# Ten tiles of gathered source rows issued row by row from the sync engine, and indirect transfers without a bound

**Profiler page.** The page is one execution under the profiler, slowest core; times in us unless marked ns, Lnnn a source line. Parts: engine busy times, 40 slices in busy tenths (PEclk is TensorE's granted clock), DMA queues, the critical chain, the costliest instruction groups (busy, mean ns, idle before and its releaser), DMA issues.

```text
span 1345.8 us, 16629 instructions
## 1 busy us (share of the span) xinstructions
PE 766.5 (57%) x3665; PEld 513.9 (38%) x3665; DVE 1086.6 (81%) x3835; ACT 797.8 (59%) x2074; POOL 1017.5 (76%) x1004
## 2 busy tenths in 40 slices
PE   1867001111222222232209999999999999998930
PEld 0433000000111111121106667677767767765630
DVE  8999899999999999999985666666666666665650
ACT  0001677777787777777785555555555556554650
POOL 6787777777777777777776777777777777777775
PEclk9998555555666666666659999999999999999975
DMA  5322999999999999999973333333344333433221
GB/s 214 125 66 76 346 388 371 361 381 369 356 375 369 381 341 351 358 344 351 344 290 93 96 101 106 110 108 109 109 114 115 114 113 115 116 112 110 90 95 64
DMA packets 85708, 287.58 MB, mean 214 GB/s; under 512 B 27598, under 2 KB 42641, under 8 KB 60776
## 3 DMA queue, kind: packets, MB, share of 16 engines
q1 hardware_dynamic: 30056, 116.45, 25.6%
q10 hardware_dynamic: 14368, 102.81, 18.4%
q0 software_dynamic: 41184, 67.26, 17.0%
HBM read 168.44 MB, written 128.85 MB: 221 GB/s over the span
## 4 chain that ended last, share of the span: by engine, by line
DVE 46%; PE 37%; DMA 8%; POOL 4%; issue 2%; ACT 2%; ACTq 0%; POOLq 0%; DVEq 0%
PE ps L831 20%; DVE bst L646 16%; DVE xy L623 14%; PE ps L803 6%; PE ps L792 6%; DMA out_dram<-xd,rix 4%; DVE mv L639 3%; DVE oh_hi L607 3%; DVE oh_lo L605 3%; PE ps L816 2%; POOL out_dram L389 2%; PE ps L825 2%; DMA xy<-in_x_dram 2%; ACT xy L435 2%; DMA out_dram<-xy 2%
## 5 line engine op out<-in xcount | busy, mean ns | idle before, releaser
L435 ACT ACTIVATE xy<-xy,nmr,rstd 128x256 f32<-128x256 f32 (+1 forms) x783 | 404.2, 587 | 159.8 <-DVE nmr L631 159.8
L379 POOL DMA_INDIRECT look<-degree_root_table,tix x396 | 394.5, 996 | 120.6 <-issue 120.0
L792 PE MATMUL ps<-xs,match 128*1 128x256 f32 x394 | 124.3, 398 | 468.0 <-ACT xs L476 372.3
L831 PE MATMUL ps<-w_sb,ab 128*128 128x256 f32 x1584 | 390.3, 402 | 0.0
L831 PEld LDWEIGHTS ps<-w_sb,ab 128*128 128x128 f32 x1584 | 308.5, 200 | 66.8 <-issue 24.8
L646 DVE BATCH_NORM_STATS2 bst<-xy 128x6 f32<-128x256 f32 (+1 forms) x783 | 262.6, 412 | 0.0
L360 POOL DMA_INDIRECT xs<-in_x_dram,rix x198 | 205.4, 1037 | 60.4 <-issue 57.7
L389 POOL DMA_INDIRECT out_dram<-xd,rix x198 | 199.1, 1006 | 65.0 <-issue 56.7
L370 POOL DMA_INDIRECT xd<-in_x_dram,rix x198 | 202.5, 1023 | 60.3 <-issue 60.3
L623 DVE TENSOR_TENSOR xy<-xy,ps 128x2048 f32<-128x2048 f32 x98 | 219.9, 2244 | 5.1 <-DMA xy<-in_x_dram 5.1
L792 PEld LDWEIGHTS ps<-xs,match 128*1 128x1 f32 x394 | 17.7, 81 | 520.5 <-issue 520.0
(11 more groups left out here) (77 smaller groups left out, 914.6 us busy)
## 6 DMA issues: line engine op xcount, KB each, us to landing
xy<-in_x_dram SPq DMA_DIRECT2D x97, 1024.0 KB, 8.6
out_dram<-xy ACTq DMA_DIRECT2D x97, 1024.0 KB, 8.5
kr<-edge_keys SPq DMA_DIRECT2D x99, 128.0 KB, 3.3
look<-degree_root_table,tix POOLq DMA_INDIRECT x396, 6.0
xs<-in_x_dram,rix POOLq DMA_INDIRECT x198, 2.9
xd<-in_x_dram,rix POOLq DMA_INDIRECT x198
out_dram<-xd,rix POOLq DMA_INDIRECT x198, 2.4
xy<-in_x_dram SPq DMA_DIRECT2D x1, 672.0 KB, 9.0
```

The lines of the kernel that those rows point to most:

```text
L379: nc.gpsimd.indirect_dma_start(look[:, t, k:k + 1], None, table, bass.IndirectOffsetOnAxis(ap=tix[:, t, k:k + 1], axis=0), bounds_check=la ...
L435: ins = nc.scalar.activation(xy[0:pc, slot, r, :], xy[0:pc, slot, r, :], ACT.Identity, scale=rstd[0:pc, slot, r:r + 1], bias=nmr[0:pc, slo ...
L792: nc.tensor.matmul(ps_c, match[:, t // 2 % NM, t % 2, 0:1], xs[:, t % KX, :], start=True, stop=True).then_inc(s_csum, 1)
L831: last = nc.tensor.matmul(acc, ab[:, q % NA, m, h, k, :], w_sb[:, m, k, :], start=False, stop=(h == 1 and m == 1 and k == KB - 1))
```

**Timings so far.**

| quantity | value |
|---|---|
| time, median of 3 (lowest to highest) | 1345.02 us (1344.88 to 1347.33) |
| the profiled execution: its own time, its span | 1347.59 us, 1345.8 us |
| busy: TensorE, VectorE, ScalarE, GpSimd | 766.5, 1086.6, 797.8, 1017.5 us |
| first scatter starts | 711.66 us |
| DMA share, 360 to 650 us | 0.96, 359 GB/s |
| DMA share, 900 to 1100 us | 0.39, 112 GB/s |
| look-ups, source gathers, destination gathers, scatters on GpSimd | 396, 198, 198, 198 |

**Computes.**

```python
ones    = jnp.ones(src.shape[0])
out_deg = jnp.maximum(segment_sum(ones, src, n), 1.0)
in_cnt  = segment_sum(ones, dst, n)
t1      = x @ W1
msg     = t1[src] + x[src] * x[dst] @ W2
msg     = msg / (sqrt(out_deg[src]) * sqrt(out_deg[dst]))[:, None]
agg     = segment_sum(msg, dst, n)
embed   = where(in_cnt > 0, t1 + agg, 0) + b
embed   = leaky_relu(embed, 0.01)
embed   = embed / max(norm(embed, axis=1), 1e-12)
out     = layernorm(x + embed)
```

**Change tried.** The sources of tiles 60, 72, ..., 168 (ten tiles) are no longer gathered by GpSimd. The sync engine reads their row numbers, 16 at a time, from a list in DRAM into registers and issues one transfer of 1 KB for each row. It does a quarter of a tile behind each of four consecutive key loads, and starts 12 pairs ahead of the tile's own pair. The gathers and look-ups lose their bound, so indices that used to be skipped are set to valid ones; the scatters keep it, with an index array of their own. Three memsets that the skipped rows needed are gone.

```diff
+    ONE = N % LO * HI + N // LO
+    BY_ROW = {2 * p for p in range(30, 90, 6)}
+    GROUP = 16
...
+    src_rows = nc.dram_tensor("source_rows", (TILES * P,), I32).ap()
...
         def sources_in(t):
-            return s_xsin[t % 8], 16 * (t // 8 + 1)
+            if t in BY_ROW:
+                return s_xsrow, 16 * TE * (sorted(BY_ROW).index(t) + 1)
+            return s_xsin[t % 8], 16 * sum(1 for k in range(t % 8, t + 1, 8) if k not in BY_ROW)
...
             sp.wait_ge(s_rows_f, 2)
+            sp.dma_start(src_rows[0:TOP * P].rearrange("(t e) -> t e", e=P), rows_i[:, 0, 0, :]).then_inc(s_src_rows, 16)
+            sp.dma_start(src_rows[TOP * P:TILES * P].rearrange("(t e) -> t e", e=P),
+                         rows_i[0:REST, 0, 1, :]).then_inc(s_src_rows, 16)
...
+            def fetch_rows(t, part):
+                if part == 0:
+                    if t == min(BY_ROW):
+                        sp.wait_ge(s_src_rows, 32)
+                    else:
+                        sp.wait_ge(s_xsrow, 16 * TE * sorted(BY_ROW).index(t))
+                    if t // 2 >= XP:
+                        sp.wait_ge(s_sums, t // 2 - XP + 1)
+                for g in range(part * P // 4, (part + 1) * P // 4, GROUP):
+                    _, rows = nc.values_load_multi_w_load_instructions(
+                        src_rows[t * P + g:t * P + g + GROUP].rearrange("(o e) -> o e", o=1),
+                        engines=[mybir.EngineType.SP], min_val=0, max_val=N - 1)
+                    for e in range(max(g, 1), g + GROUP):
+                        sp.dma_start(xs[e:e + 1, t % KX, :], x[bass.ds(rows[e - g], 1), :]).then_inc(s_xsrow, 16)
+
             def pair_step(q):
                 if is_pair(q + NK):
                     load_keys(q + NK)
+                for part in range(4):
+                    if 2 * (q - part + 12) in BY_ROW:
+                        fetch_rows(2 * (q - part + 12), part)
...
-            nc.gpsimd.memset(xd[:, :, :], 0.0).then_inc(s_xd_zero, 1)
...
             def gather_sources(p):
                 if p >= XP:
                     pool.wait_ge(s_sums, p - XP + 1)
                 for t in (2 * p, 2 * p + 1):
-                    if t >= 8:
-                        pool.wait_ge(s_xsin[t % 8], 16 * (t // 8))
+                    if t in BY_ROW:
+                        continue
+                    if t >= 8 and t - 8 not in BY_ROW:
+                        pool.wait_ge(*sources_in(t - 8))
                     nc.gpsimd.indirect_dma_start(
-                        xs[:, t % KX, :], None, x, bass.IndirectOffsetOnAxis(ap=rix[:, t, 0:1], axis=0),
-                        bounds_check=last_row, oob_is_err=False).then_inc(s_xsin[t % 8], 16)
+                        xs[:, t % KX, :], None, x, bass.IndirectOffsetOnAxis(ap=rix[:, t, 0:1], axis=0)).then_inc(s_xsin[t % 8], 16)
...
-                        out, bass.IndirectOffsetOnAxis(ap=rix[:, t, 1:2], axis=0), xd[:, t % KD, :], None,
+                        out, bass.IndirectOffsetOnAxis(ap=six[:, t, 0:1], axis=0), xd[:, t % KD, :], None,
...
-            nc.vector.tensor_copy(rix[:, :, 0], cols[:, 0, :])
+            nc.vector.tensor_scalar(rix[:, :, 0], cols[:, 0, :], float(N - 1), None, ALU.min)
+            nc.vector.tensor_scalar(rix[:, :, 1], cols[:, 1, :], float(N - 1), None, ALU.min)
...
-                setup(nc.vector.memset(tix[0:1, :, :], SKIP))
+                setup(nc.vector.memset(tix[0:1, :, :], ONE))
```

More of the change, by code:

```diff
@@ L127, in gnn_resnorm @@
         rix = sb("rix", [P, TILES, 2], I32)
+        six = sb("six", [P, TILES, 1], I32)
         look = sb("look", [P, TILES, 2])
@@ L193, in gnn_resnorm @@
         s_zero = sem("s_zero")
-        s_xd_zero = sem("s_xd_zero")
         s_look_one = sem("s_look_one")
@@ L230, in gnn_resnorm @@
         s_xsin = sems("s_xsin", 8)
+        s_xsrow = sem("s_xsrow")
+        s_src_rows = sem("s_src_rows")
         s_xdin = sems("s_xdin", 8)
@@ L348, in _ @@
             nc.gpsimd.iota(iota_i[:, :], pattern=[[1, HI]], base=0, channel_multiplier=0).then_inc(s_iota, 1)
-            nc.gpsimd.memset(xd[:, :, :], 0.0).then_inc(s_xd_zero, 1)
-            last_entry = pool.to_reg(TABLE - 1)
             last_row = pool.to_reg(N - 1)
@@ L370, in gather_dests @@
                     nc.gpsimd.indirect_dma_start(
-                        xd[:, t % KD, :], None, x, bass.IndirectOffsetOnAxis(ap=rix[:, t, 1:2], axis=0),
-                        bounds_check=last_row, oob_is_err=False).then_inc(s_xdin[t % 8], 16)
+                        xd[:, t % KD, :], None, x, bass.IndirectOffsetOnAxis(ap=rix[:, t, 1:2], axis=0)).then_inc(s_xdin[t % 8], 16)
             def look_up(g):
@@ L380, in look_up @@
                             look[:, t, k:k + 1], None, table,
-                            bass.IndirectOffsetOnAxis(ap=tix[:, t, k:k + 1], axis=0),
-                            bounds_check=last_entry, oob_is_err=False).then_inc(s_look[g % NL], 16)
+                            bass.IndirectOffsetOnAxis(ap=tix[:, t, k:k + 1], axis=0)).then_inc(s_look[g % NL], 16)
             def scatter(p):
@@ L394, in _ @@
             pool.wait_ge(s_keys, 32)
+            pool.wait_ge(s_src_rows, 32)
             pool.wait_ge(s_bias3, 96)
-            nc.gpsimd.memset(xs[0:1, 0, :], 0.0).then_inc(s_xd_zero, 1)
-            pool.wait_ge(s_xd_zero, 2)
             for p in range(XP):
@@ L581, in _ @@
             nc.vector.tensor_copy(cols_i[:, :, :], cols[:, 0:2, :])
-            nc.vector.tensor_copy(rix[:, :, 0], cols[:, 0, :])
+            nc.vector.tensor_scalar(rix[:, :, 0], cols[:, 0, :], float(N - 1), None, ALU.min)
+            nc.vector.tensor_scalar(rix[:, :, 1], cols[:, 1, :], float(N - 1), None, ALU.min)
             setup(nc.vector.tensor_tensor(same[:, :], cols[:, 1, :], cols[:, 2, :], ALU.is_equal))
             setup(nc.vector.memset(same[0:1, :], 1.0))
-            nc.vector.scalar_tensor_tensor(out=rix[:, :, 1], in0=same[:, :], scalar=float(SKIP),
+            nc.vector.scalar_tensor_tensor(out=six[:, :, 0], in0=same[:, :], scalar=float(SKIP),
                                            in1=cols[:, 1, :], op0=ALU.mult, op1=ALU.add).then_inc(s_rix, 1)
@@ L589, in _ @@
                                           ALU.logical_shift_right))
-            setup(nc.vector.tensor_copy(hilo[:, :, :, :], hilo_i[:, :, :, :]))
-            nc.vector.memset(look[0:1, :, :], 1.0).then_inc(s_rix, 1)
+            nc.vector.tensor_copy(hilo[:, :, :, :], hilo_i[:, :, :, :]).then_inc(s_rix, 1)
             dve.wait_ge(s_rix, 2)
@@ L851, in _ @@
             pe.wait_ge(s_clip, 1)
-            pe.wait_ge(s_xd_zero, 2)
             for kind, n in order:
```

**Outcome.** The edit cost 46.3% of the run time.

| | before | after |
|---|---|---|
| time, median | 1345.08 us (4 runs) | 1967.61 us (4 runs) |
| ratio, 95% interval | | 1.463 (1.460 to 1.465) |
| span of the profiled execution | 1345.8 us | 1965.7 us |
| first scatter starts | 711.66 us | 706.34 us |
| busy: TensorE, VectorE, ScalarE, GpSimd | 766.5, 1086.6, 797.8, 1017.5 us | 858.1, 1068.8, 796.6, 960.0 us |

What follows compares the result with a forecast made beforehand. The sync engine's row fetching was to replace GpSimd's backlog as the limit: start at about 740 us, ten tiles 635 us, last 24 pairs 157 us, emptying some 30 us, about 1560 us in all, range 1320 to 1760 us.

Steps and rivals of the forecast that it cites:

- What bounds the kernel: Behind the dense part (about 705 us), GpSimd's backlog, 7.9 us a pair against TensorE's 6.54; ten gathers removed save 13 us.
- The bounds: On GpSimd's other 264 gathers, dropping the bounds might shave some hundredths of a microsecond each, at most some ten microseconds.
- The dropped big memset: Dropping the big memset, like rewriting the indices, was said to lie off the path.
- A late sync engine: Keys load on the sync engine only three pairs ahead, so its lateness holds up VectorE's match and then TensorE.
- The cost of a row: Sync engine's row fetch, transfer plus register work: 0.5 us a row, 64 us a tile, where 0.31 us a row fits.
- its upper case: Sync engine's row fetch at 0.65 us a row: about 1750 us for the kernel.
- The rest of the sum: Around the ten tiles: fetching starts at about 740 us; the last 24 pairs take 157 us, emptying the pipeline some 30 us.
- The way to the other side: Sync engine issues in 0.29 us or less, register reads almost free: about 1325 us; faster by over 0.2% given 0.27.

**Why the prediction was right in its mechanism and wrong in its size.**

**The main cause.** The sync engine spends 0.82 us of instruction time on each of the 1,270 rows: 0.30 us to issue a transfer, 0.11 us for its computed address, and 0.41 us to read and check the row number. That is 105 us for a tile that TensorE passes in 39 us, and the key loads wait in the same engine. With the same 1,270 transfers but row numbers fixed in the program the kernel took 1315.5 us instead of 1967.6 us, so it is the register work (the reads, the checks and the computed address) that turns a gain into the loss.

**What bounds the kernel** (GpSimd's backlog of scatters and gathers behind the dense part): right. With the row numbers fixed in the program the kernel took 13.7 us less than with every tile gathered by GpSimd and no bounds (1315.5 against 1329.2 us). That is what the ten gathers are worth once nothing else stands in the way, against 13 us forecast.

**The bounds** (some hundredths of a microsecond a gather, at most some ten microseconds): about right. With the bounds and the memsets gone and every tile gathered by GpSimd, the gathers behind 700 us took 13.0 us less, about 50 ns each.

**The dropped big memset, taken as off the path**: wrong, by a small amount. That same kernel gained 16.7 us, not 13.0. In the kernel before, a cast on VectorE took 12.95 us beside GpSimd's memset of 13.74 us; without the memset it took 0.28 us, and the dense part and the first scatter came 4.7 us earlier. No run drops the memset alone.

**A late sync engine holds up the keys, then VectorE, then TensorE**: right. VectorE's match waited 729.6 us for keys in 40 places, which are the 40 parts of the ten tiles. With three tiles fetched row by row instead of ten the kernel took 1491.9 us with the keys on the sync engine and 1326.0 us with them on ScalarE's queue, where each fetch also began earlier.

**The cost of a row, taken as 0.5 us: here the prediction failed.** 0.5 us lay between the fastest small transfers, one every 0.29 us, and one-row transfers at 0.63 us. It left at most 0.21 us a row for reading, checking and address, which no row priced. The issue was indeed at the fast end, 0.30 us with a fixed address, but the register work adds 0.52 us. A read of 16 numbers takes 2.06 us, the range check 0.25 us a number, and the address 0.11 us a transfer. The forecast added up the start of the fetching, ten tiles and what stands behind the last; with 105 us a tile and the other two as measured that gives 729 + 10 x 105 + 179 = 1958 us. Even its upper case, 0.65 us a row and 1750 us, left too little room for the reads: in the trace they and the issues follow one another on the one engine and add up in full.

**The rest of the sum** held, in part by luck. The fetching began at 729 us (740 forecast). Behind the last fetch stood 179 us (187 forecast, the last pairs and the emptying of the pipeline), but by two errors that cancel: 20 pairs were left and not 24, 131 us instead of 157 us, and first keys and emptying took 48 us instead of 30 us. The gathers left on GpSimd behind 700 us are 266, not 264, which changes nothing.

**The way to the other side** (issues of 0.29 us or less and reads that cost almost nothing: 1325 us): what the kernel with fixed row numbers did, at 1315.5 us. Its rows came every 0.30 us, so that a tile took 40.8 us where six pairs take 39.2 us, and GpSimd's backlog hid the difference. The condition on the reads was not met: the reads alone, without a transfer, brought the kernel to 1416.2 us.

Of the 0.25 us a number, 147 ns are one ALU instruction and 18 ns the assertion. What either would cost alone was not tried, nor whether the reads could do without them.

**What to carry to other kernels.**

- Before work is moved to an engine that only issues transfers, count its instructions, not only its transfers: here a transfer with a computed row cost 0.82 us of the sync engine and one with a fixed row 0.30 us. Held against the time in which the consumer passes them (0.31 us a row), that decides it.
- An in-order queue that also carries something needed soon is a bad place for long bursts: here the keys were three pairs ahead, 20 us, and a quarter of a tile took 26 us. Three fetches of 105 us cost 166 us in front of the keys, and nothing with the keys on another queue and a lead of 118 us.
- An indirect transfer on GpSimd was about 50 ns cheaper without its bound. Where GpSimd is the limit and the indices can be made valid beforehand, that alone is worth trying: 13 us, 1.0%, in the gathers behind 700 us here.
- A memset at the start that looks free on its own engine may hold up another: here a cast of 0.28 us took 12.95 us beside one.

**What the hardware showed beyond that.**

- The granted clock of TensorE fell with the stops. From 900 to 1100 us, a stretch of steady stalls, it is 0.71 of full speed on average, where it was 1.00 in the same stretch before (columns: busy time and count of TensorE, weight loads, VectorE, ScalarE, GpSimd, then the clock, the DMA share and GB/s):

```profile
900.00:1100.00 200.00, 91.02 (x377) 62.28 (x375) 48.48 (x173) 42.18 (x132) 65.24 (x67) 0.71 0.17 51
```

  Right behind a stop the matmuls run at the lower level. In the kernel with three tiles and the keys on the sync engine, a group of eight takes 2.00 us right behind a wait for keys, in a stretch with a granted clock of 0.50 (1.2 GHz), and 1.09 us a pair later, at 1.00 (2.4 GHz). In the changed kernel this doesn't set the pace: the sync engine is at its next part in the meantime, and that part lasts longer than the pair.

```profile
842.38 2.00 PE ps L832 x8
...
850.74 1.09 PE ps L832 x8
```

```profile
836.00:846.00 10.00, 4.63 (x16) 2.73 (x16) 7.29 (x26) 5.01 (x17) 2.42 (x3) 0.50 0.27 68
850.00:860.00 10.00, 10.00 (x54) 6.60 (x53) 7.38 (x25) 6.39 (x21) 7.56 (x9) 1.00 0.42 121
```

- The 1,270 row transfers took two packets each: hardware queue 1 carried 32,824 packets with them and, with only the bounds dropped, 30,284. Their traffic is small, and the DMA share was 0.41 with them (row numbers fixed, 900 to 1100 us) where it was 0.39 before.
